# Weaving the single half tiles of a routed feed-forward layer on TensorE

## The chip, the core and the metric

The kernel runs on one core of a Trainium2 chip. The metric is the device time of one execution, in microseconds (us), from the first to the last thing that the core does. The engines are TensorE (PE: matmuls; PEld: loading its stationary operand), VectorE (DVE), ScalarE (ACT), GpSimd (POOL) and SyncE (SP, which here only issues DMAs). Each has its own sequencer and runs its own program; they meet at semaphores.

## What is computed

The reference is one transformer block over 4 x 1024 tokens of width 256: bucketed linear attention with a layer norm, then a feed-forward layer with one shared expert and the two best of 8 experts for each token, then a second layer norm. The feed-forward part is what the change touches:

```python
def _ffn(x, w1, b1, w2, b2):
    h = jax.nn.gelu(x @ w1.T + b1)
    return h @ w2.T + b2
...
logits = xf @ router_w.T + router_b
routing = jax.nn.softmax(logits, axis=-1)
sel_w, sel_idx = jax.lax.top_k(routing, TOP_K)
sel_w = sel_w / sel_w.sum(axis=-1, keepdims=True)
comb = jnp.zeros_like(routing).at[jnp.arange(U)[:, None], sel_idx].set(sel_w)
shared_out = _ffn(xf, shared_w1, shared_b1, shared_w2, shared_b2)
def body(acc, params):
    w1, b1, w2, b2, we = params
    return (acc + we[:, None] * _ffn(xf, w1, b1, w2, b2), None)
...
x = _layernorm(x + _L0_ffn_ref(x, ...), axis=-1)
```

The width of the layer is 256, that of its hidden part 1024, so a hidden row is 8 chunks of 128.

## The kernel before

The first 220 us or so are the attention, which also writes the token rows to DRAM and, for every token and each of its two experts, a row into a slot of that expert. What follows is a row of 56 feed-forward tiles, numbered `i`:

- tiles 0 to 10 (`HEAD`): 256 tokens each through the shared expert;
- tiles 11 to 41 (`FULL` = 31 of them, `n` = 0 to 30): 256 slot rows of one expert each;
- tiles 42 to 50 (`SINGLE` = 9, `n` = 31 to 39): what is left of each expert, half tiles of 128 slot rows, called singles;
- tiles 51 to 55 (from `TAIL`): the last 256-token tiles of the shared expert, in which the second layer norm of all tokens is done beside.

Values and weights are split into a high and a low bfloat16 part, and three products are added up. A tile is done in two layers. In the **first layer** (L637) each of the 8 chunks `f` takes 6 matmuls (3 products x 2 halves of the 256 inputs) of weights against the rows of the tile (`XT`) into the PSUM bank `H[f % 4]`: 256 columns wide in a full tile, 128 in a single. ScalarE applies gelu to the bank (L757) into `hf` and, for every two chunks, makes the high part `hh` (`high`, L745); VectorE makes the low part `hl` (`low`, L1019). In the **second layer** (L656) `hh` or `hl` is the stationary operand and 256 columns of the second weights stream past: 6 matmuls for each chunk in a full tile, 3 in a single, into the banks `Y[0]` and `Y[1]` (a single uses `Y[0]` alone).

VectorE then adds the bias row `b2` (L1047), multiplies by the gate (L1051), and GpSimd adds the rows to the residual rows in DRAM by an indirect DMA (`add_rows`, L1192); for this it takes row numbers and gates out of a small table of marks (`extract`, L1177 and L1180). Each `add_rows(n)` first waits until all adds before it have landed, because two tiles may hit the same row.

What sets the order around the change:

- TensorE does the first layer of a tile, waits for the bank pair (`s_yo`, count of output halves done) and for the low parts (`s_lo`), does the second layer, then the next tile. A chunk `f` of the first layer waits for gelu `f - 4` (`s_g`), since there are four banks.
- ScalarE waits in chunk `f` (even) for the low part that frees its `hf` buffer: `wait(act, s_lo, 4 * i + f // 2 - 1)`. In `high` at `g == 0` it waits until the tile before has left `hh` (`s_y`, count of tiles whose second layer is done).
- VectorE does `low` four times and then `outputs`, in that order, tile after tile.
- SP loads the rows of the tile two ahead when the first layer that used the buffer is done (L402, a transposing DMA), then the marks (L404), then the bias row (L436), which waits until the tile before the last has been output.
- After the slot tiles SP waits for all adds (`st_add`) before it loads the residual rows again: two for the own tiles (L428), then eleven (L498) for the layer norm, whose VectorE part (L1063, L1066, L1068, L1073) stands between the `low` calls of tiles 52 to 55. `outputs` of tile 51 (L1036) needs the first of these loads.
- The singles run in a loop of four rounds of two after the first one, which is written out. In the loop the numbers waited for are computed in registers too (L252, `ALU_OP`).

## Time and profile before

| | |
|---|---|
| three runs | 799.38, 799.85, 802.51 us; median 799.85 |
| the profiled execution, by its own clock | 801.53 us |
| its span in the trace | 799.7 us |
| TensorE | busy 760.8 us, 95% of the span |
| weight loads | 628.5 us, 79% |
| ScalarE, VectorE, GpSimd | 58%, 47%, 50% |
| DMA, mean | 133 GB/s |
| granted TensorE clock, mean | 0.988 of full speed |

The busy time of TensorE counts a matmul from its start to its modelled end, and matmuls overlap, so 95% does not say that the array is at its peak: what it can do in a stretch is read from the distance between matmuls.
### The profile page before, as it was taken

The page shows a single profiled execution, that of the slowest core. Times are in us where ns is not written, and L with a number is a line of the kernel's source. Part 1 is how long each engine was busy: PE and PEld are TensorE (multiplying, and loading weights), DVE is VectorE, ACT ScalarE, POOL GpSimd, SP SyncE. Part 2 cuts the span into 40 slices and gives each one's busy share as a digit, 9 for nine tenths or more (in the row PEclk, how much of TensorE's full clock was granted, in tenths as well). Part 3 has the DMA queues.
Part 4 walks back from the last instruction along what each step waited for, and adds up shares of the span by engine and source line. Part 5 has one row for each costly group of instructions (what it writes and reads, how often), then busy time and mean ns, then how long its engine had stood idle before and what let it go on. Part 6 is the DMA issues. An engine that isn't in the chain of part 4 may idle for free.

```text
span 799.7 us, 22790 instructions
## 1 busy us (share of the span) xinstructions
PE 760.8 (95%) x6493; PEld 628.5 (79%) x6509; DVE 373.6 (47%) x1025; ACT 463.5 (58%) x1045; POOL 400.0 (50%) x457
## 2 busy tenths in 40 slices
PE   5999999998799999999999999999999999989985
PEld 3777777776578888888888888888888886667874
DVE  4666666666683333333433433433333333323574
ACT  4787878786435555555555555555555555445564
POOL 2788888887148787033333333333333333222374
PEclk9999999999699999999999999999999999999998
DMA  7777686776369995343334444443434433323743
GB/s 229 250 227 256 231 261 238 238 248 180 110 175 256 280 273 161 79 61 60 60 59 60 66 66 66 66 56 57 59 61 64 66 54 55 52 40 53 225 135 104
DMA packets 135032, 106.64 MB, mean 133 GB/s; under 512 B 71376, under 2 KB 124368, under 8 KB 134992
## 3 DMA queue, kind: packets, MB, share of 16 engines
q1 hardware_dynamic: 121696, 88.37, 40.2%
q0 software_dynamic: 13296, 17.77, 13.5%
q8 instruction: 21, 0.34, 0.2%
q14 instruction: 19, 0.16, 0.1%
HBM read 49.73 MB, written 42.87 MB: 116 GB/s over the span
## 4 chain that ended last, share of the span: by engine, by line
PE 83%; DVE 7%; issue 4%; ACT 2%; POOL 2%; DMA 1%; SPq 0%; ACTq 0%; DVEq 0%; POOLq 0%
PE bank L637 31%; PE bank L656 30%; PE bank L550 8%; PE bank L541 5%; PE bank L610 3%; PE bank L600 3%; DVE region L1019 2%; ACT region L745 1%; PE bank L581 1%; DVE region L1063 1%; PE bank L561 1%; PE bank L570 1%; PE bank L576 1%; DMA const<-in_const 1%; ACT region L757 1%
## 5 line engine op out<-in xcount | busy, mean ns | idle before, releaser
L757 ACT ACTIVATE region<-bank,b 128x256 f32<-128x256 f32 (+1 forms) x448 | 203.2, 454 | 266.3 <-PE bank L637 218.5
L637 PE MATMUL bank<-region,weights 128*128 128x256 bf16 (+1 forms) x2688 | 300.8, 267 | 7.4 <-issue 5.8
L637 PEld LDWEIGHTS bank<-region,weights 128*128 (+1 forms) x2688 | 251.4, 98 | 52.4 <-issue 14.2
L656 PE MATMUL bank<-weights,region 128*128 (+1 forms) x2472 | 282.0, 273 | 5.5 <-DVE region L1019 4.6
L656 PEld LDWEIGHTS bank<-weights,region 128*128 128x128 bf16 x2472 | 237.2, 98 | 41.4 <-DVE region L1019 7.2
L1019 DVE TENSOR_TENSOR region<-region 128x512 bf16<-128x512 f32 (+1 forms) x224 | 146.2, 653 | 230.7 <-ACT region L745 228.5
L1192 POOL DMA_INDIRECT residual_rows<-region,row_slot x71 | 113.8, 1603 | 154.2 <-DVE region L1051 140.4
L745 ACT ACTIVATE region<-region 128x512 bf16<-128x512 f32 (+1 forms) x224 | 131.7, 588 | 1.8
L1177 POOL TENSOR_SCALAR row_slot<-mark,const 128x1 int32<-128x1 f32 x71 | 23.0, 330 | 122.1 <-DMA residual_rows<-region,row_slot 104.7
L1163 POOL DMA_INDIRECT slot_rows_split<-region,slot_i x64 | 69.1, 1080 | 18.1 <-issue 14.9
L550 PE MATMUL bank<-region 128*128 128x256 bf16 (+1 forms) x369 | 69.4, 332 | 8.5 <-DMA const<-in_const 7.8
L1123 POOL TENSOR_TENSOR weights<-region,weights 128x1152 f32 (+1 forms) x32 | 76.0, 2375 | 0.0
L1047 DVE TENSOR_TENSOR region<-bank,region 128x256 f32<-128x256 f32 x71 | 27.2, 420 | 80.5 <-PE bank L656 80.5
L550 PEld LDWEIGHTS bank<-region 128*128 128x128 bf16 x384 | 38.5, 106 | 26.4 <-DMA const<-in_const 7.4
L541 PE MATMUL bank<-region 128*128 128x136 f32 x256 | 46.2, 303 | 2.0 <-ACT region L722 1.4
L541 PEld LDWEIGHTS bank<-region 128*128 128x128 f32 x256 | 34.4, 191 | 16.5 <-issue 8.6
L728 ACT ACTIVATE weights<-region 128x1152 f32 (+1 forms) x32 | 37.3, 1164 | 0.2 <-DMA region<-in_ffn 0.2
L702 ACT ACTIVATE region<-region 128x256 f32<-128x256 f32 x32 | 13.3, 417 | 36.5 <-DVE region L814 36.5
L610 PE MATMUL bank<-region 128*128 128x256 f32 x128 | 33.0, 380 | 0.6 <-ACT region L696 0.6
L1129 POOL TENSOR_TENSOR region<-region,const 128x1 f32<-128x1 f32 x32 | 17.6, 551 | 28.6 <-DVE region L808 28.4
L1118 POOL TENSOR_TENSOR region<-region 128x256 bf16<-128x256 f32 x32 | 21.5, 671 | 16.6 <-ACT region L678 14.6
L792 DVE TENSOR_TENSOR region<-bank,const 128x272 f32<-128x272 f32 x60 | 26.5, 441 | 5.0 <-PE bank L541 3.9
(123 smaller groups left out, 575.5 us busy)
## 6 DMA issues: line engine op xcount, KB each, us to landing
region<-in_ffn SPq DMA_DIRECT2D x32, 576.0 KB, 4.1
slot_rows_split<-zero SPq DMA_DIRECT2D x31, 286.5 KB, 4.0
region<-token_rows_split SPq DMA_DIRECT2D x16, 512.0 KB, 6.4
region<-residual_rows SPq DMA_DIRECT2D x27, 256.0 KB, 5.4
region<-in_b SPq DMA_DIRECT2D x40, 128.0 KB, 3.2
region<-in_xT SPq DMA_DIRECT2D x16, 256.0 KB, 4.1
region<-in_x SPq DMA_DIRECT2D x32, 128.0 KB, 4.0
token_rows_split<-region SPq DMA_DIRECT2D x32, 128.0 KB, 3.8
```

Of the source, the lines that this page charges most:

```text
L541: mm = pe.matmul(ctx_ps[:, g, :], ek[k % 2][r][:, g * P:(g + 1) * P], vx[k % 2][:, g, :], start=(k == 0 and r == 0 and g == 0), stop=(k == ...
L550: mm = pe.matmul(out, xs[k % 2][:, xp * KC + c, :], wqkv[wp][:, c, lo:hi], start=(n == 0 and c == 0), stop=(n == len(terms) - 1 and c == K ...
L610: mm = pe.matmul(WO[:, 0:D], attnT[k % 2][:, g * P:(g + 1) * P], wout[:, g, :], start=(g == 0), stop=(g == KC - 1))
L637: mm = pe.matmul(H[f % 4][:, 0:halves * P], weights(part * ALL_W + c * FF + f * P, P), XT[p][:, xpart * KC + c, 0:halves * P], start=(m == ...
L656: mm = pe.matmul(Y[h][:, 0:D], src[:, f, h * P:(h + 1) * P], w2, start=(f == 0 and part == 0 and src is hh), stop=(f == FC - 1 and src is hl))
L728: act.activation(w_part(t, 0), stage[k % 2], ACT.Copy).then_inc(s_wh, 1)
L745: act.activation(hh[:, 2 * g:2 * g + 2, 0:halves * P], hf[g % 2][:, :, 0:halves * P], ACT.Copy)\
L757: act.activation(hf[f // 2 % 2][:, f % 2, 0:halves * P], H[f % 4][:, 0:halves * P], ACT.Gelu_apprx_tanh, bias=bias).then_inc(s_g, 1)
L1019: dve.tensor_tensor(hl[:, 2 * g:2 * g + 2, 0:halves * P], hf[g % 2][:, :, 0:halves * P], hh[:, 2 * g:2 * g + 2, 0:halves * P], ALU.subtrac ...
L1123: pool.tensor_tensor(w_part(t, 1), stage[k % 2], w_part(t, 0), ALU.subtract).then_inc(s_wl, 1)
L1163: pool.indirect_dma_start(slot_d, bass.IndirectOffsetOnAxis(ap=slot_i[:, c, k:k + 1], axis=0), sc_f[q][:, t, :], None).then_inc(st_sc[q], 16)
L1192: pool.indirect_dma_start(res_d, bass.IndirectOffsetOnAxis(ap=idx_s[p][:, h:h + 1], axis=0), yo[p][:, h, :], None, compute_op=ALU.add).the ...
```

## The change

TensorE no longer does a single's two layers one behind the other. Chunk `f` of the second layer of single `n` (`single_out`, 3 matmuls) is followed by chunk `f` of the first layer of single `n + 1` (`single_hidden`, 6 matmuls); the first single's first layer is put in the same way between the chunks of the second layer of the last full tile (`along`). The number of the expert is loaded one tile ahead. For this

- gelu buffer `hf`, `hh` and `hl` are used by halves: a single takes the columns 0 to 127 or 128 to 255 by its parity (`columns`);
- the output bank is `Y[n % 2]`;
- the rows are loaded into four half buffers `XS` (the two halves of the two `XT`), up to three singles ahead, with semaphores `ld_XS` of their own;
- VectorE does the four `low` of single `n` and then `outputs` of single `n - 1`;
- GpSimd's and SP's steps stay as they are but for the order of the loads, and the singles are written out on every engine, with constants to wait for, where a loop stood.

No matmul, activation or DMA is added or removed. The core of the diff:

```diff
+        XS = [XT[n % 2][:, :, n // 2 * P:(n // 2 + 1) * P] for n in range(4)]
...
-            tile(HEAD + FULL, (HEAD + FULL) % 2, FULL, 1)
-            with loop(eng, HEAD + FULL + 1, TAIL, 2) as i0:
-                for j in range(2):
-                    tile(i0 + j, (HEAD + FULL + 1 + j) % 2, i0 + (j - HEAD), 1)
+            singles()
+
+        def columns(n):
+
+            return slice(0, TILE) if n is None or not isinstance(n, int) or n < FULL else slice(n % 2 * P, n % 2 * P + P)
...
+            def load_single(q):
+
+                sp.wait_ge(s_h, 8 * (HEAD + FULL + (q - 3 if q >= 4 else q % 2 - 1)))
+                sp.dma_start_transpose(XS[q % 4], single_rows[q]).then_inc(ld_XS[q % 4], 16)
+
+            def load_single_mark(n, p):
+
+                sp.wait_ge(s_ext, 3 * (n - 1))
+                sp.dma_start(mark[p][:, 0:1, :], single_mark[n - FULL]).then_inc(ld_mark[p], 16)
...
+            load_single(0)
+            load_single(1)
+            for n in range(FULL, SLOT_TILES):
+                if n + 2 < SLOT_TILES:
+                    load_single(n + 2 - FULL)
+                load_single_mark(n, (HEAD + n) % 2)
+                load_b2(HEAD + n, n)
...
+            def single_hidden(n, base, f):
+
+                i, q = HEAD + n, n - FULL
+                if f == 0:
+                    pe.wait_ge(ld_XS[q % 4], 16 * (q // 4 + 1))
+                pe.wait_ge(s_g, 8 * i + f - 3)
+                for m, (part, xpart) in enumerate(terms):
+                    for c in range(KC):
+                        mm = pe.matmul(H[f % 4][:, 0:P],
+                                       W[:, bass.ds(base + (part * ALL_W + c * FF + f * P), P)],
+                                       XS[q % 4][:, xpart * KC + c, :],
+                                       start=(m == 0 and c == 0), stop=(m == len(terms) - 1 and c == KC - 1))
+                mm.then_inc(s_h, 1)
+
+            def single_out(n, base, f):
+
+                i = HEAD + n
+                if f == 0:
+                    pe.wait_ge(s_yo, 2 * (i - 1) if n > FULL else 2 * i)
+                if f % 2 == 0:
+                    pe.wait_ge(s_lo, 4 * i + f // 2 + 1)
+                for part, src in ((0, hh), (1, hh), (0, hl)):
+                    mm = pe.matmul(Y[n % 2][:, 0:D], src[:, f, columns(n)],
+                                   W[:, bass.ds(base + (part * ALL_W + KC * FF + f * D), D)],
+                                   start=(f == 0 and part == 0 and src is hh), stop=(f == FC - 1 and src is hl))
+                if f == FC - 1:
+                    mm.then_inc(s_y, 1)
+
+            def singles():
+
+                last, base = expert_base(FULL - 1), expert_base(FULL)
+                tile(HEAD + FULL - 1, (HEAD + FULL - 1) % 2, FULL - 1, base=last,
+                     along=lambda f: single_hidden(FULL, base, f))
+                following = expert_base(FULL + 1)
+                for n in range(FULL, SLOT_TILES):
+                    ahead = None
+                    for f in range(FC):
+                        single_out(n, base, f)
+                        if n + 1 < SLOT_TILES:
+                            single_hidden(n + 1, following, f)
+                        if f == FC // 2 and n + 2 < SLOT_TILES:
+                            ahead = expert_base(n + 2)
+                    base, following = following, ahead
...
-                    wait(act, s_y, i)
-                act.activation(hh[:, 2 * g:2 * g + 2, 0:halves * P], hf[g % 2][:, :, 0:halves * P], ACT.Copy)\
+                    wait(act, s_y, i - 1 if n is not None and isinstance(n, int) and n > FULL else i)
+                act.activation(hh[:, 2 * g:2 * g + 2, columns(n)], hf[g % 2][:, :, columns(n)], ACT.Copy)\
...
+            def singles():
+
+                tile(HEAD + FULL - 1, (HEAD + FULL - 1) % 2, FULL - 1)
+                for n in range(FULL, SLOT_TILES + 1):
+                    for g in range(4) if n < SLOT_TILES else ():
+                        low(HEAD + n, g, n)
+                    if n > FULL:
+                        outputs(HEAD + n - 1, (HEAD + n - 1) % 2, n - 1, None, 1)
```

TensorE, before: one chunk of the first layer of a single in the loop (L252 computes the number waited for, each L637 `ISA` an address, `x3` are three matmuls without one).

```order
L252 REGISTER_ALU
L637 ISA [waits s_g]
L637 MATMUL bank<-region,weights 128x128
L637 ISA
L637 MATMUL bank<-region,weights 128x128 x3
L637 ISA
L637 MATMUL bank<-region,weights 128x128
L637 ISA
L637 MATMUL bank<-region,weights 128x128
```

TensorE, the change: one chunk of both layers in the middle of the singles (L697 is the second layer, L683 the first, L631 the load of an expert's number, which stands once in a single).

```order
L697 ISA [waits s_lo]
L697 MATMUL bank<-weights,region 128x256
L697 ISA
L697 MATMUL bank<-weights,region 128x256 x2
L683 ISA [waits s_g]
L683 MATMUL bank<-region,weights 128x128
L683 ISA
L683 MATMUL bank<-region,weights 128x128 x3
L683 ISA
L683 MATMUL bank<-region,weights 128x128
L683 ISA
L683 MATMUL bank<-region,weights 128x128
```

A chunk of both layers is 9 matmuls with 6 register instructions among them; the register instruction for the number waited for (L252) is gone.

VectorE, the change, from the last full tile on (L1083 is `low`, L1111 and L1115 are the bias and the gate in `outputs`; the rows after go on in the same way).

```order
L1083 TENSOR_TENSOR region<-region 128x512 [waits s_hh] x4
L1111 TENSOR_TENSOR region<-bank4,region 128x256 [waits ld_b20,st_add,s_y]
L1111 TENSOR_TENSOR region<-bank5,region 128x256
L1115 TENSOR_SCALAR region<-region,gate_slot1 128x256 [waits s_yb,s_ext]
L1115 TENSOR_SCALAR region<-region,gate_slot1 128x256 [waits s_yb]
L1083 TENSOR_TENSOR region<-region 128x2x128 [waits s_hh] x8
L1111 TENSOR_TENSOR region<-bank5,region 128x256 [waits st_add,ld_b21,s_y]
L1115 TENSOR_SCALAR region<-region,gate_slot0 128x256 [waits s_yb,s_ext]
L1083 TENSOR_TENSOR region<-region 128x2x128 [waits s_hh] x4
```

The first `low` of the singles stands behind both output halves of the last full tile, whose second layer already has the first single's first layer between its chunks; the output of a single stands behind all four `low` of the next.

## Rows read from the trace of the kernel before

**Rows 1.** The page: the chain that ended last, by engine.

```profile
PE 83%; DVE 7%; issue 4%; ACT 2%; POOL 2%; DMA 1%; SPq 0%; ACTq 0%; DVEq 0%; POOLq 0%
```

**Rows 2.** Windows: the nine singles, the tail.

```profile
core 0: us, PE busy (x) PEld busy (x) DVE busy (x) ACT busy (x) POOL busy (x), PEclk, DMA share, GB/s
659.28:733.30 74.02, 67.29 (x650) 49.52 (x648) 22.82 (x56) 35.49 (x108) 20.82 (x26) 1.00 0.33 52
733.30:799.70 66.40, 54.29 (x482) 46.07 (x479) 38.03 (x129) 37.10 (x76) 31.85 (x32) 0.96 0.48 142
```

**Rows 3.** Timeline of PE: start us, us, engine, line, op, count, [idle before].

```profile
648.70 5.40 PE L637 MATMUL bank<-region,weights 128*128 128x256 bf16 x48
653.94 5.50 PE L656 MATMUL bank<-weights,region 128*128 x48
659.28 4.11 PE L637 MATMUL bank<-region,weights 128*128 128x128 bf16 x48
...
717.73 4.73 PE L637 MATMUL bank<-region,weights 128*128 128x128 bf16 x48 [0.92 <-issue]
725.83 4.73 PE L637 MATMUL bank<-region,weights 128*128 128x128 bf16 x48 [0.47 <-issue]
730.66 2.81 PE L656 MATMUL bank<-weights,region 128*128 x24
733.30 5.40 PE L637 MATMUL bank<-region,weights 128*128 128x256 bf16 x48
```

**Rows 4.** Waits of PE in the singles, 659.28 to 733.3: us, times, longest.

```profile
PE bank L637 <- issue: 5.8, 8, 1.0
```

**Rows 5.** Line L637, 659.27 to 659.86: durations in ns, first and last start us.

```profile
L637 PE MATMUL bank<-region,weights x11: 219/219/219, 659.3 to 659.8; 128*128 128x128 bf16 x11
L637 PEldq FUSED_REGOPS  x4: 46/46/46, 659.3 to 659.6; - x4
```

**Rows 6.** Line L637, 660.02 to 663.10, chunks 3 to 8 of the first single.

```profile
L637 PEldq FUSED_REGOPS  x24: 46/46/46, 660.0 to 663.1; - x24
```

**Rows 7.** Lines L625 and then L252, 657.9 to 659.2: loading an expert's number.

```profile
L625 PEldq TENSOR_LOAD <-expert_i x1: 304/304/304, 658.1 to 658.1; - x1
...
L252 PEldq EVENT_SEMAPHORE  x1: 51/51/51, 658.8 to 658.8; - x1
```

**Rows 8.** Timeline of DVE behind the last full tile.

```profile
659.48 0.76 DVE L1047 TENSOR_TENSOR region<-bank,region 128x256 f32<-128x256 f32 x2 [1.94 <-PE bank L656]
660.15 0.61 DVE L1051 TENSOR_SCALAR region<-region,gate_slot 128x256 f32<-128x256 f32 x2
661.58 0.43 DVE L1019 TENSOR_TENSOR region<-region 128x256 bf16<-128x256 f32 x1 [0.82 <-ACT region L745]
```

**Rows 9.** Timeline of all engines, from the last single into the tail.

```profile
718.73 1.63 POOL L1192 DMA_INDIRECT residual_rows<-region,row_slot  x1 [2.96 <-DVE region L1051]
...
723.18 0.32 POOL L1177 TENSOR_SCALAR row_slot<-mark,const 128x1 int32<-128x1 f32 x1 [2.82 <-issue]
...
731.72 0.43 DVE L1019 TENSOR_TENSOR region<-region 128x256 bf16<-128x256 f32 x1 [0.28 <-ACT region L745]
...
733.70 0.42 DVE L1047 TENSOR_TENSOR region<-bank,region 128x256 f32<-128x256 f32 x1 [1.56 <-PE bank L656]
...
735.37 1.56 POOL L1192 DMA_INDIRECT residual_rows<-region,row_slot  x1 [6.40 <-DVE region L1051]
...
740.01 1.09 SPq L428 DMA_DIRECT2D region<-residual_rows  x2
...
743.98 0.76 DVE L1036 TENSOR_TENSOR region<-bank,region 128x256 f32<-128x256 f32 x2 [2.15 <-PE bank L656]
...
746.97 0.69 DVE L1019 TENSOR_TENSOR region<-region 128x512 bf16<-128x512 f32 x1 [2.23 <-ACT region L745]
```

**Rows 10.** Landing of line L498's loads, and issues by line, 640 to 745.

```profile
DMA to landing us min/median/max: 4.8/5.4/6.3
...
region<-slot_rows_split SPq DMA_TRANSPOSE x9, 2.7
```

More of the change, by code:

```diff
@@ L298, in build, with ffn_tiles @@
         out_v = out_d.rearrange("(t h p) n -> t p h n", h=2, p=P)
-        def ffn_tiles(eng, tile, first, before_slots=lambda: None):
+        def ffn_tiles(eng, tile, first, singles, before_slots=lambda: None):
             first(tile)
@@ L654, in tile @@
                         w2 = weights(part * ALL_W + KC * FF + f * D, D)
-                        for h in range(halves):
+                        for h in range(2):
                             mm = pe.matmul(Y[h][:, 0:D], src[:, f, h * P:(h + 1) * P], w2,
@@ L666, in first @@
                 tile(2, 0, None)
-            ffn_tiles(pe, tile, first, lambda: pe.wait_ge(s_experts, 1))
+            ffn_tiles(pe, tile, first, singles, lambda: pe.wait_ge(s_experts, 1))
             tail_tiles(pe, lambda i, p: tile(i, p, None))
@@ L775, in first @@
                 tile(2, 0, None)
-            ffn_tiles(act, tile, first, lambda: act.wait_ge(s_experts, 1))
+            def singles():
+                for n in range(FULL - 1, SLOT_TILES):
+                    tile(HEAD + n, (HEAD + n) % 2, n)
+            ffn_tiles(act, tile, first, singles, lambda: act.wait_ge(s_experts, 1))
             for j in range(N_FFN - TAIL):
@@ L1074, in shifts, with tile, singles @@
                     .then_inc(s_shift2, 1)
-            def tile(i, p, n, halves=2, between={}, own=None):
+            def tile(i, p, n, between={}, own=None):
                 for g in range(4):
-                    low(i, g, halves)
+                    low(i, g)
                     for part in between.get(g, ()):
                         part()
-                outputs(i, p, n, own, halves)
+                outputs(i, p, n, own)
+            def singles():
+                tile(HEAD + FULL - 1, (HEAD + FULL - 1) % 2, FULL - 1)
[4 more added lines that the diff above has]
+                        outputs(HEAD + n - 1, (HEAD + n - 1) % 2, n - 1, None, 1)
             def first(tile):
@@ L1093, in first @@
                 tile(2, 0, None)
-            ffn_tiles(dve, tile, first)
+            ffn_tiles(dve, tile, first, singles)
             for j in range(N_FFN - TAIL):
@@ L1182, in add_rows @@
             def add_rows(n, p, then_halves=2, halves=2):
-                wait(pool, st_add, 32 * n if halves == 2 else added(n) if isinstance(n, int) else 16 * (n + FULL))
+                wait(pool, st_add, 32 * n if halves == 2 else added(n))
                 if then_halves:
@@ L1201, in _ @@
             add_rows(FULL - 1, (HEAD + FULL - 1) % 2, 1)
-            add_rows(FULL, (HEAD + FULL) % 2, 1, 1)
-            with loop(pool, FULL + 1, SLOT_TILES - 2, 2) as n0:
-                for j in range(2):
-                    add_rows(n0 + j, (HEAD + FULL + 1 + j) % 2, 1, 1)
-            add_rows(SLOT_TILES - 2, (TAIL - 2) % 2, 1, 1)
-            add_rows(SLOT_TILES - 1, (TAIL - 1) % 2, 0, 1)
+            for n in range(FULL, SLOT_TILES):
+                add_rows(n, (HEAD + n) % 2, int(n + 1 < SLOT_TILES), 1)
             for m in range(len(pairs) + 1):
```

71 lines of the change are left out of this document (33 added, 38 removed).

## The prediction, made before the change was run

> **What bounds the kernel.** I read the chain of waits first: 83% of it is TensorE and only 4% "issue" [rows 1]. So a saving has to come out of TensorE's own time. The windows then tell the stages apart: in the 74.02 us of the nine singles TensorE is busy for 67.29 us at a full granted clock (1.00, the 2.4 GHz level), while VectorE and ScalarE are busy for less than half of them [rows 2]. The timeline of TensorE gives the lengths. The last full slot tile takes 653.94 - 648.70 = 5.24 us for its first layer, 48 matmuls of 256 columns, so 0.109 us for each [rows 3]. A single has half of that in columns, yet its first layer takes 4.11 us where it is written out and 4.73 us in the loop [rows 3], and the nine together 733.30 - 659.28 = 74.02 us, 8.22 us each. Its second layer, 24 matmuls of 256 columns, takes 733.30 - 730.66 = 2.64 us [rows 3], the same 0.109 us for each. So the second layer goes at the array's pace and the first does not.
>
> What holds the first layer is seen in two short stretches. When TensorE comes out of a full tile with work queued up, 11 matmuls of 128 columns start within 0.56 us, 0.056 us apart: that is what the array can do [rows 5]. After that the register instructions set the pace: 24 of them, four for each chunk, from 660.0 to 663.1, so about 0.131 us for one and 0.52 us for a chunk whose six matmuls need 6 x 0.056 = 0.34 us of the array [rows 6]. In the second layer a chunk has two register instructions (0.26 us) and 3 x 0.109 = 0.33 us of matmuls, so there the array is the slower of the two. Between singles the expert's number is loaded while nothing is queued: idle "issue" time of 5.8 us in eight places [rows 4].
>
> **Why weaving can help.** A chunk of both layers has six register instructions, 6 x 0.131 = 0.79 us, and 0.33 + 0.34 = 0.66 us of array work. TensorE's sequencer can run on to the slow-to-issue first layer while the array works at the second. Then a chunk costs the larger number, 0.79 us, where the written-out single costs 4.11 / 8 + 0.33 = 0.84 us and the loop 4.73 / 8 + 0.33 = 0.92 us [rows 3]. The gain is thus not the whole overlap: the sequencer becomes the bound.
>
> **The sum**, from 648.70 (first layer of the last full slot tile) to the start of the tail, 84.60 us before [rows 3]:
> - Two experts' numbers are now loaded ahead of that tile. One load holds the sequencer from 658.1 to 658.8, 0.7 us [rows 7], and hides behind queued matmuls; I take the second as not hidden: 0.7 us (0 to 0.7).
> - First layer: 5.24 us, unchanged.
> - Its second layer with the first single's first layer woven in: 8 x (6 x 0.109 + 6 x 0.056) = 7.9 us. The array sets this pace, since six register instructions need only 0.79 of the 0.99 us.
> - The handover. ScalarE's first `high` of the first single waits for the full tile's second layer, and VectorE does both output halves of that tile before the first `low`. Of the full tile, the output begins 659.48 and ends 660.15 + 0.61 = 660.76, that is 1.59 us after the last second-layer matmul's start (659.28 - 0.11) [rows 3, 8]. Now that matmul starts 0.44 us before the end of the woven stretch (six first-layer matmuls follow it), so the outputs end 1.15 us after it; a `low` of 0.43 us [rows 8] and a tenth or two for TensorE to wake make 1.8 us of idle array. Bounds: 1.3 us, if `low` overlapped the outputs, and 2.5 us, if ScalarE and VectorE answer each other once more before the second chunk. Before, this tile had no such wait: the next first layer covered it.
> - Eight stages of second layer of `n` with first layer of `n + 1`: 48 x 0.131 = 6.3 us each, plus two plain semaphore waits of about 0.1 us, plus in seven of them 0.7 us for a number that is now loaded in the middle, where the sequencer has no lead to hide it. 7 x 7.2 + 6.5 = 56.8 us. Bounds per register instruction: 0.110 us, if array and sequencer were both at the array's 0.66 us per chunk, and 0.148 us, the loop's 4.73 / 32 [rows 3].
> - The last single's second layer alone: 2.6 us.
>
> Together 0.7 + 5.2 + 7.9 + 1.8 + 56.8 + 2.6 = 75.1 us, **9.5 us less**.
>
> One part gives some back. Outputs of a single now stand behind the next single's four `low`. The last of these ends 732.15 in the last single, 1.49 us after the second layer began (733.30 - 2.64) [rows 3, 9]. The last but one single's output so begins 1.55 us into the last second layer; its add is issued 735.37 - 733.70 = 1.67 us later; the next may go 723.18 - 718.73 = 4.45 us after that, and the last add lands 740.01 - 735.37 = 4.64 us after its issue [rows 9]. With 0.3 us between them that is 12.6 us after the last second layer's start, 10.0 us into the tail, against 740.01 - 733.30 = 6.7 us before. The first residual load then lands at most 743.98 - 740.01 = 3.97 us later [rows 9], 13.9 us into the tail; with the 0.76 us of the output VectorE is free at 14.7, where its next `low` started at 746.97 - 733.30 = 13.7 us before [rows 9]. That `low` is on the chain. I take **1.0 us lost**; bounds are 0, if the load lands in 3 us, and 2.5 us, if it takes the 5.4 us of the eleven loads behind it [rows 10].
>
> At no cost I put the row loads: now up to three singles ahead, the tightest one (second single) starts with the end of the last full tile's first layer and has 8 us for a landing of 2.7 us [rows 10]. SP's queue puts it ahead of marks and bias rows, which are wanted later still. GpSimd's ring of add, landing and extraction (4.45 us plus some 1.3 us for extraction and wake-up) is 5.8 us, under the stage's 7.2. ScalarE's 35.5 us and VectorE's 22.8 us of work in 74 [rows 2] fit in 60.
>
> The profiled execution took 801.53 us by its own clock; 801.53 - 8.5 = 793.0. It ran 1.68 us over the median of the runs, so for the median I say **791.4 us**.
>
> **A rule beside the trace.** The 11 matmuls within 0.56 us show 0.056 us for a 128-column matmul with its weight load [rows 5]. The Trainium skill ("TensorE: Matmul & The Clock Gate", section "Back-to-back issue gap") states some 81 ns for a sustained stream of such pairs. By it a stage would need 8 x (0.327 + 0.486) = 6.5 us of array instead of 6.3 of sequencer, the woven full tile 9.1 instead of 7.9, and the total would be 794.3. The trace's stretch is short but clean, so I keep its number.
>
> **The rivals.**
> - *The layers do not overlap* (0.12). If the lead that the sequencer gains in three long matmuls is too short, each first-layer matmul goes on costing what it does written out, 4.11 / 48 = 0.086 us [rows 3]. A stage is then 8 x (0.327 + 0.514) = 6.7 us instead of 6.3 and the woven tile 9.3 instead of 7.9: 3.5 + 1.4 us back, 796.3 us. A register pace of 0.148 us gives 48 x 0.017 x 8 = 6.5 us back, 797.9 us. For it: the fast stretch came after a long lead, out of 256-column matmuls. Against: in front of the first single, three register instructions were through before the array needed them.
> - *The array sets the pace* (0.06). If the register instructions ran on while matmuls are queued and cost nothing, a stage falls to GpSimd's ring, 5.8 us: 7 x 1.4 + 0.7 = 10.5 us more off, 781 us. Against it stands the pace of 0.131 us with no array work waiting [rows 6].
> - *Slower: each change of layer stalls the sequencer* (0.08). Between the two groups of register instructions (last at 659.6, next shown at 660.0, with one in between, since a single has 32) two intervals took 0.4 us where 0.26 is the pace [rows 5, 6]: 0.14 us too much, shortly after the change from second to first layer. If each of the 8 x 16 changes cost that, it is 18 us, 809 us. It turns the sign at 8.5 / 128 = 0.066 us for a change, and is a measurable loss from 0.1 us. Against: the other changes of layer, at the pace of the row, show nothing between the end of one layer and the start of the next but the waits named.
>
> **How the numbers follow.** A measurement here can tell 0.5%, 4.0 us, from no change. The forecast has 0.70 with 788 to 795 us (the bounds of handover, number loads and tail, and 0.124 to 0.139 us for a register instruction), and 0.04 goes to the same mechanism with a gain just over 4 us. With the array's 0.06 that makes 0.80 for faster, 0.12 for within 0.5%, 0.08 for slower. The range 786 to 797 us holds the forecast and the first half of the case without overlap.
>
> **What would show it.** Right: the timeline of TensorE shows the start of the tail about 9.5 us earlier; stages of 7.2 us in which register instructions are 0.13 us apart; a wait of 1.8 us for VectorE's `low` ahead of the first single's second layer and none later; idle "issue" near each number's load; the last add some 10 us into the tail, and a first `low` of tile 52 about 1 us late. Wrong: stages under 6 us (the array), over 7.7 us with long gaps behind each change of layer, waits of TensorE for gelu, row loads or outputs within the stages, or a tail longer by more than 2.5 us.

## The result, and the profile after

The changed kernel takes **790.5 us** (median of 4 runs, 788.9 to 791.6) against 799.7 us for the kernel before on the same chip: ratio 0.988, 95% interval 0.985 to 0.991. In a second session it took 789.8 us against 800.5, ratio 0.986 (0.984 to 0.988). The forecast was 791.4 us. The total was well met, but that hides two mis-sized steps and a gain that belongs to none of the terms. The profiled execution took 791.41 us, with a span of 789.5 us.

The page after: the table of the engines (busy us, share of the span, instructions), and the chain that ended last, by engine.

```profile
PE 754.0 (96%) x6508; PEld 625.3 (79%) x6509; DVE 372.1 (47%) x1025; ACT 465.4 (59%) x1045; POOL 398.4 (50%) x457
...
PE 85%; DVE 7%; issue 3%; POOL 2%; ACT 2%; DMA 1%; SPq 0%; DVEq 0%; POOLq 0%; ACTq 0%
```

TensorE's share of the chain rose from 83% [rows 1] to 85%, "issue" fell from 4% to 3%: as before, only TensorE's own time could be won. The timeline of TensorE shows where (start us, us, engine, line, operation, count, idle before; L650 and L669 are the layers of a full tile, L683 and L697 first and second layer of a single; rows left out repeat the pattern).

```profile
643.64 5.40 PE L669 MATMUL bank<-weights,region 128*128 x48
649.40 5.43 PE L650 MATMUL bank<-region,weights 128*128 128x256 bf16 x48 [0.36 <-issue]
654.67 0.82 PE L669 MATMUL bank<-weights,region 128*128 x6
655.33 0.50 PE L683 MATMUL bank<-region,weights 128*128 128x128 bf16 x6
655.66 0.82 PE L669 MATMUL bank<-weights,region 128*128 x6
...
661.60 0.82 PE L669 MATMUL bank<-weights,region 128*128 x6
663.33 0.60 PE L683 MATMUL bank<-region,weights 128*128 128x128 bf16 x6 [0.92 <-ACT region L816]
664.68 0.51 PE L697 MATMUL bank<-weights,region 128*128 x3 [0.75 <-DVE region L1083]
...
671.88 0.51 PE L697 MATMUL bank<-weights,region 128*128 x3
...
676.60 0.52 PE L697 MATMUL bank<-weights,region 128*128 x3 [0.58 <-issue]
...
721.62 2.81 PE L697 MATMUL bank<-weights,region 128*128 x24
724.26 5.40 PE L650 MATMUL bank<-region,weights 128*128 128x256 bf16 x48
```

Read against the sum of the prediction:

| stretch | forecast | measured | from |
|---|---|---|---|
| second number load | 0.7 | 0.5 | 649.40 - 643.64 = 5.76, where 5.24 is the array's time |
| first layer of the last full tile | 5.24 | 5.27 | 654.67 - 649.40 |
| woven full tile | 7.9 | 7.9 | to the array's end of it, about 662.6; a chunk is 0.99 |
| handover | 1.8 | 2.1 | 664.68 less that end; two waits, 0.92 and 0.75 |
| eight stages | 56.8 | 56.9 | 721.62 - 664.68; the lengths are 7.20, 7.11, 7.25, 7.24, 7.17, 7.20, 7.15 and 6.62 |
| last second layer | 2.6 | 2.64 | 724.26 - 721.62 |

The same distance that took 84.6 us before [rows 3] now takes 724.26 - 649.40 plus the 0.5 of the load, 75.4 us: 9.2 us less, where the sum said 9.5.

Windows of the woven full tile, the first and the second stage (us, then each engine's busy time, granted clock, DMA share):

```profile
649.40:661.60 12.20, 12.20 (x132) 11.09 (x133) 3.89 (x8) 6.66 (x15) 3.65 (x3) 1.00 0.42 63
664.68:671.88 7.20, 7.20 (x72) 6.18 (x73) 2.12 (x5) 5.01 (x16) 3.60 (x4) 0.76 0.50 75
671.88:678.99 7.11, 6.52 (x75) 5.18 (x73) 2.39 (x6) 4.44 (x13) 1.63 (x1) 1.00 0.37 55
```

In the second stage TensorE counts as busy for 6.5 of 7.1 us with a free clock, yet its 72 matmuls need 8 x (0.327 + 0.336) = 5.3 us of array. A record of a 128-column matmul lasts 0.219 us [rows 5], though the next can start 0.056 us after it. So "busy" in this column also covers the time by which the next matmul is late, as long as it starts before the record of the last one ends.

Finally the row loads and adds. The tail's first us, all engines:

```profile
724.62 1.63 POOL L1265 DMA_INDIRECT residual_rows<-region,row_slot  x1 [0.48 <-POOL gate_slot L1253]
...
728.69 1.56 POOL L1265 DMA_INDIRECT residual_rows<-region,row_slot  x1 [2.44 <-DMA residual_rows<-region,row_slot]
...
733.02 0.91 SPq L436 DMA_DIRECT2D region<-residual_rows  x2
...
736.21 0.76 DVE L1100 TENSOR_TENSOR region<-bank,region 128x256 f32<-128x256 f32 x2 [3.41 <-DMA region<-residual_rows]
...
737.93 0.69 DVE L1083 TENSOR_TENSOR region<-region 128x512 bf16<-128x512 f32 x1 [0.97 <-ACT region L803]
```

The last add is issued 728.69 - 724.26 = 4.4 us into the tail and the residual load at 8.8, where 10.0 was forecast. VectorE waits 3.41 us for it, but the `low` behind comes 737.93 - 724.26 = 13.67 us into the tail, the same as before [rows 9]. Nothing was lost in the tail.

### The profile page after: what moved, and what is told of

It is laid out like the page before. It is cut to its first block, busy times and chain, and to the rows that moved or that the text cites. A ratio compares the mean times of both kernels' runs of the same rounds, so it can differ in the third digit from the quotient of the medians.

```text
span 789.5 us, 22426 instructions
## 1 busy us (share of the span) xinstructions
PE 754.0 (96%) x6508; PEld 625.3 (79%) x6509; DVE 372.1 (47%) x1025; ACT 465.4 (59%) x1045; POOL 398.4 (50%) x457
## 3 DMA queue, kind: packets, MB, share of 16 engines
q0 software_dynamic: 13296, 17.77, 13.7%
## 4 chain that ended last, share of the span: by engine, by line
PE 85%; DVE 7%; issue 3%; POOL 2%; ACT 2%; DMA 1%; SPq 0%; DVEq 0%; POOLq 0%; ACTq 0%
PE bank L650 28%; PE bank L669 27%; PE bank L559 8%; PE bank L550 5%; PE bank L697 4%; PE bank L683 3%; PE bank L619 3%; PE bank L609 3%; DVE region L1083 2%; PE bank L590 1%; DVE region L1127 1%; PE bank L570 1%; ACT region L803 1%; PE bank L579 1%; DMA const<-in_const 1%
## 5 line engine op out<-in xcount | busy, mean ns | idle before, releaser
L816 ACT ACTIVATE region<-bank,b 128x256 f32<-128x256 f32 (+1 forms) x448 | 202.8, 453 | 251.3 <-PE bank L650 186.8
L669 PE MATMUL bank<-weights,region 128*128 (+1 forms) x2256 | 257.6, 273 | 4.4 <-DVE region L1083 4.3
L650 PE MATMUL bank<-region,weights 128*128 128x256 bf16 x2256 | 259.2, 276 | 1.5 <-issue 0.4
L1083 DVE TENSOR_TENSOR region<-region 128x512 bf16<-128x512 f32 (+1 forms) x224 | 146.1, 652 | 230.3 <-ACT region L803 230.3
L650 PEld LDWEIGHTS bank<-region,weights 128*128 (+1 forms) x2256 | 219.7, 99 | 35.5 <-issue 5.1
L669 PEld LDWEIGHTS bank<-weights,region 128*128 128x128 bf16 x2256 | 218.0, 98 | 35.0 <-DVE region L1083 7.2
L803 ACT ACTIVATE region<-region 128x512 bf16<-128x512 f32 (+1 forms) x224 | 131.7, 588 | 5.5 <-PE bank L669 3.7
L559 PE MATMUL bank<-region 128*128 128x512 bf16 (+1 forms) x384 | 70.3, 335 | 8.3 <-DMA const<-in_const 8.3
L1236 POOL DMA_INDIRECT slot_rows_split<-region,slot_i x64 | 66.3, 1036 | 18.1 <-issue 14.9
L1111 DVE TENSOR_TENSOR region<-bank,region 128x256 f32<-128x256 f32 x71 | 27.1, 419 | 69.5 <-PE bank L669 68.8
L697 PE MATMUL bank<-weights,region 128*128 x216 | 37.0, 283 | 4.2 <-issue 3.3
L683 PE MATMUL bank<-region,weights 128*128 128x128 bf16 x432 | 39.4, 223 | 0.9 <-ACT region L816 0.9
L683 PEld LDWEIGHTS bank<-region,weights 128*128 x432 | 31.9, 99 | 6.9 <-issue 1.5
```

The source lines that it names most:

```text
L559: mm = pe.matmul(out, xs[k % 2][:, xp * KC + c, :], wqkv[wp][:, c, lo:hi], start=(n == 0 and c == 0), stop=(n == len(terms) - 1 and c == K ...
L650: mm = pe.matmul(H[f % 4][:, 0:TILE], weights(part * ALL_W + c * FF + f * P, P), XT[p][:, xpart * KC + c, :], start=(m == 0 and c == 0), s ...
L669: mm = pe.matmul(Y[h][:, 0:D], src[:, f, h * P:(h + 1) * P], w2, start=(f == 0 and part == 0 and src is hh), stop=(f == FC - 1 and src is hl))
L683: mm = pe.matmul(H[f % 4][:, 0:P], W[:, bass.ds(base + (part * ALL_W + c * FF + f * P), P)], XS[q % 4][:, xpart * KC + c, :], start=(m == ...
L697: mm = pe.matmul(Y[n % 2][:, 0:D], src[:, f, columns(n)], W[:, bass.ds(base + (part * ALL_W + KC * FF + f * D), D)], start=(f == 0 and par ...
L803: act.activation(hh[:, 2 * g:2 * g + 2, columns(n)], hf[g % 2][:, :, columns(n)], ACT.Copy)\
```

## The experiments

Each ran beside the kernel before on the same chip; ratios are to that. Four lengths are read from TensorE's timeline of each: **approach** (start of tile 40 to start of tile 51, the first of the tail: two full tiles and all singles), **tail** (start of tile 51 to start of tile 55), **end** (start of tile 55 to the last instruction) and one **stage** (where nothing is woven, one single). The numbers of the tiles are those of the section on the kernel before.

| kernel | us | ratio (95%) | approach | tail | end | stage |
|---|---|---|---|---|---|---|
| before | 799.7 | 1 | 95.1 | 46.34 | 20.06 | 8.2 |
| the change | 790.5 | 0.988 (0.985 to 0.991) | 85.9 | 46.32 | 18.87 | 7.2 |
| written out, not woven | 794.7 | 0.992 (0.991 to 0.994) | 90.2 | 46.32 | 18.86 | 7.7 |
| woven, fixed addresses | 776.6 | 0.970 (0.967 to 0.972) | 70.8 | 47.97 | 18.86 | 5.3 |
| written out, fixed addresses | 784.5 | 0.979 (0.977 to 0.981) | 79.6 | 46.31 | 18.88 | 6.5 |
| one more address per chunk | 799.0 | 0.997 (0.996 to 0.999) | 94.0 | 46.35 | 18.89 | 8.2 |
| gelu ahead of `high` | 790.0 | 0.986 (0.984 to 0.989) | 85.7 | 46.34 | 18.87 | 7.3 |
| short handover | 790.3 | 0.987 (0.984 to 0.989) | 85.2 | 46.33 | 18.87 | 7.2 |
| numbers in tiles 11, 12 | 787.5 | 0.983 (0.981 to 0.986) | 81.1 | 46.34 | 18.89 | 6.5 |
| both of these | 787.5 | 0.983 (0.981 to 0.985) | 80.6 | 46.32 | 18.86 | 6.5 |
| numbers in tile 2 | 786.5 | 0.983 (0.981 to 0.984) | 80.4 | 46.31 | 18.87 | 6.5 |
| tile 2 and short handover | 786.0 | 0.982 (0.980 to 0.984) | 79.7 | 46.34 | 18.89 | 6.5 |

### How much is weaving, how much is writing out?

The kernel before with its loops over singles written out on every engine:

```diff
-            with loop(eng, HEAD + FULL + 1, TAIL, 2) as i0:
-                for j in range(2):
-                    tile(i0 + j, (HEAD + FULL + 1 + j) % 2, i0 + (j - HEAD), 1)
+            for i in range(HEAD + FULL + 1, TAIL):
+                tile(i, i % 2, i - HEAD, 1)
...
```

> The kernel before with the singles written out instead of looped, nothing woven. Theory (register instructions set TensorE's pace; the loop's extra ones, L252 and the branch, cost their time too): a single falls from 8.22 us to 4.1 + 2.6 + about 0.8 us for the number and the waits, 7.5 to 7.7 us, so 4 to 6 us off, 794 to 796 us. More than half of what the change brought would then be the writing out. Rival (the gain is the weaving; the loop's overhead is hidden): 8.1 us for a single and 799 us.

Its timeline of TensorE (L635 first, L654 second layer):

```profile
657.85 4.05 PE L635 MATMUL bank<-region,weights 128*128 128x128 bf16 x48
661.91 2.98 PE L654 MATMUL bank<-weights,region 128*128 x24
...
665.66 4.35 PE L635 MATMUL bank<-region,weights 128*128 128x128 bf16 x48 [0.77 <-issue]
...
727.00 5.40 PE L635 MATMUL bank<-region,weights 128*128 128x256 bf16 x48
```

(727.00 - 657.85) / 9 = 7.68 us for a single where it was 8.22. The approach is 4.9 us shorter, and the change is 4.3 us shorter again. So of the 9.2 us a little over half comes from singles that are no longer in a loop; weaving, net of the handover and the second number, gives the rest. Of the 0.61 us that each of the eight looped singles got shorter, 0.38 us shows in its first layer (4.35 us against 4.73 [rows 3]), where the instruction for the number to wait for (L252) stands. That instruction and the branch of the loop went together, so their shares are not shown apart.

### Is it the sequencer that paces the stages?

The change, with the weights of the singles at addresses fixed at build time:

```diff
             def expert_base(n):
+                if isinstance(n, int) and n >= FULL:
+                    return (n - FULL) % EXPERTS * EW
...
```

This leaves out the routing of the singles: they go through the wrong experts, so the results are wrong, while the number and the shapes of the matmuls stay the same. The address instructions and the number loads go together.

> The change with constant weight addresses in the singles (expert n - 31 modulo 8 instead of the routed one), so without register instructions and number loads there; the work is the same otherwise. Theory: a stage of 7.2 us falls to the next bound, GpSimd's ring of about 5.8 us or the array's 5.3 us: 779 to 781 us, at the lowest 775. Rival (matmuls and weight loads at change of layer set the pace, not register instructions): stages stay at 6.5 us or more and the time over 785 us.

Windows of one of its stages, and its indirect adds in the singles (GpSimd's timeline):

```profile
672.63:677.93 5.30, 5.30 (x76) 5.03 (x73) 2.39 (x6) 4.32 (x14) 2.23 (x4) 1.00 0.56 86
```

```profile
676.52 1.63 POOL L1270 DMA_INDIRECT residual_rows<-region,row_slot  x1 [0.18 <-POOL gate_slot L1258]
...
681.56 1.64 POOL L1270 DMA_INDIRECT residual_rows<-region,row_slot  x1 [0.18 <-POOL gate_slot L1258]
...
686.86 1.63 POOL L1270 DMA_INDIRECT residual_rows<-region,row_slot  x1 [0.18 <-POOL gate_slot L1258]
```

The stage falls from 7.2 to 5.30 us (the first, behind the handover, to 5.79), and there TensorE's array is busy without a gap: the 5.3 us that 24 x 0.109 + 48 x 0.056 gives. The expectation for this kernel rested on the prediction's 5.8 us for GpSimd's ring; that was wrong. The adds start 5.04 and 5.30 us apart. Each of these follows 0.18 us behind GpSimd's own extraction, so the ring itself turns in this time and has little room left; but TensorE waits for nothing in these seven stages, so the array sets their pace.

The other direction, one address instruction more in each chunk of the first layer of a single:

```diff
-                                       W[:, bass.ds(base + (part * ALL_W + c * FF + f * P), P)],
+                                       W[:, bass.ds((other[0] if (m, c) == (1, 0) else base) +
+                                                    (part * ALL_W + c * FF + f * P +
+                                                     (2 * q + 2 if (m, c) == (1, 0) else 0)), P)],
...
```

> The change with one register instruction more in each first-layer chunk of the singles: one of the six matmuls takes its weights from an address of its own (the expert of tile 41 with a small shift, so that product is a wrong one). Theory: 64 chunks of the eight stages x 0.124 to 0.131 us = 8 us more, 798 to 799 us, stages of 8.2 us; nothing more in the woven full tile, where the array sets the pace. Rival (array-bound stages): no change, 790.5 us.

```profile
672.06:680.29 8.23, 7.53 (x73) 5.65 (x73) 2.48 (x7) 4.29 (x13) 2.04 (x3) 1.00 0.38 48
```

The first layer in this stage has 40 register instructions where it had 32, and 48 matmuls as before. The stage grows from 7.11 to 8.23 us in this windows row, and the approach by 8.2 us: 0.128 us for each of the 64 instructions in the eight stages, the pace of [rows 6]. Added alone, or taken away together with the number loads, address instructions move the stage while the matmuls stay the same.

### Does weaving bring anything once addresses are free?

The fixed addresses (and so the wrong experts again) without weaving:

```diff
                 if n is None:
                     base = EXPERTS * EW
+                elif isinstance(n, int) and n >= FULL:
+                    base = (n - FULL) % EXPERTS * EW
...
```

> The singles written out, not woven, with constant weight addresses as in the run beside it. Theory: the first layer shrinks to 8 x 0.34 = 2.7 us, but then ScalarE's 8 gelus and 4 high parts (4.6 us) and the low parts behind them are in the open, so a single costs some 7 us, over 1 us more than woven with the same addresses. Rival (only register instructions ever held the singles): 2.7 + 2.6 = 5.4 us, as fast as woven.

One of its singles on TensorE (L637 first, L656 second layer):

```profile
664.84 2.84 PE L637 MATMUL bank<-region,weights 128*128 128x128 bf16 x48
667.52 0.82 PE L656 MATMUL bank<-weights,region 128*128 128x256 bf16 x6
668.64 0.83 PE L656 MATMUL bank<-weights,region 128*128 128x256 bf16 x6 [0.31 <-DVE region L1019]
669.96 1.53 PE L656 MATMUL bank<-weights,region 128*128 128x256 bf16 x12 [0.49 <-DVE region L1019]
671.33 2.84 PE L637 MATMUL bank<-region,weights 128*128 128x128 bf16 x48
```

A single takes 6.5 us, not the 5.3 of the woven one: when the first layer takes 2.7 us, ScalarE and VectorE can't finish the halves of `h` in time, and the second layer waits for `low` (L1019) twice in each single, 7.2 us in all nine. Woven, the same `low` has a whole stage. So weaving covers two things, the slow issue and the chain through ScalarE and VectorE; in the kernel with computed addresses only the first is seen, as there the other engines have time anyway.

### The handover

ScalarE's fourth gelu of the first single stands behind its first `high`, which waits for the last full tile's second layer. The change, with that gelu put first:

```diff
-                    if f % 2 == 0 and f:
+                    first_single = isinstance(n, int) and n == FULL
+                    if f % 2 == 0 and f and not (first_single and f == 2):
                         high(i, f // 2 - 1, n)
+                    if first_single and f == 3:
+                        high(i, 0, n)
```

> The change with one order turned: in the first single ScalarE does its fourth gelu ahead of the first high part, which waits for the full tile's second layer. Theory (the wait of 0.9 us ahead of the first single's last chunk is this gelu, stuck behind the high part; but VectorE's outputs and low part end at 664.07, so most of the handover stays): that wait vanishes, the second layer of the first single starts 0.4 to 0.5 us earlier, 790.0 us. Rival (the wait is ScalarE being late with its work): the wait stays, no change.

In the change the handover reads so (timeline of ScalarE and VectorE; L816 is the gelu, L803 `high`, L1083 `low`, L1111 and L1115 the output):

```profile
662.46 0.76 DVE L1111 TENSOR_TENSOR region<-bank,region 128x256 f32<-128x256 f32 x2 [4.20 <-PE bank L669]
662.52 0.42 ACT L803 ACTIVATE region<-region 128x256 bf16<-128x256 f32 x1 [3.71 <-PE bank L669]
662.84 0.35 ACT L816 ACTIVATE region<-bank,b 128x128 f32<-128x128 f32 x1
663.13 0.61 DVE L1115 TENSOR_SCALAR region<-region,gate_slot 128x256 f32<-128x256 f32 x2
663.65 0.42 DVE L1083 TENSOR_TENSOR region<-region 128x256 bf16<-128x256 f32 x1
```

With the order turned TensorE's wait for ScalarE is gone, yet its second layer starts only 0.26 us earlier, as VectorE's outputs and `low`, which end at 664.07 in the change, come when they came. What shrinks is the time from the end of that `low` to the first matmul of the second layer: 664.68 - 664.07 = 0.6 us in the change, 664.11 - 663.77 = 0.34 us with the gelu first. This link alone is worth 0.2 us of the approach. The version with both links, where the first single gets an output bank of its own, so that VectorE can do the outputs after the first `low`:

```diff
...
-                tile(HEAD + FULL - 1, (HEAD + FULL - 1) % 2, FULL - 1)
+                for g in range(4):
+                    low(HEAD + FULL - 1, g)
+                low(HEAD + FULL, 0, FULL)
+                outputs(HEAD + FULL - 1, (HEAD + FULL - 1) % 2, FULL - 1)
```

> The change with the handover made short: the order of ScalarE as in gelu_first, the first single's second layer in a free PSUM bank (so that it need not wait for the full tile's outputs), and VectorE's first low part of the single ahead of those outputs. Theory: 2.1 us of lost array time fall to about 0.9, so 789.3 us; if the idle time brought the half clock, the clock stays full, but that alone changes nothing, since register instructions set the pace. Rival (the half clock cost time too): 787.5 us or less.

The second layer starts 1.1 us earlier, but the first stage takes 7.7 instead of 7.2 us, probably since the outputs that were put off have to be done in it, though no run separates this; 0.7 us is left, about half of what was expected. In total time it can't be told from the change (0.987 and 0.988).

The two also answer a question on the clock. The same ten microseconds in the change, and in the short handover:

```profile
662.00:672.00 10.00, 8.33 (x83) 6.82 (x82) 3.73 (x10) 6.23 (x19) 3.61 (x4) 0.83 0.38 56
```

```profile
662.00:672.00 10.00, 8.21 (x92) 6.36 (x90) 3.76 (x11) 5.93 (x19) 3.38 (x3) 1.00 0.44 66
```

### The numbers, moved to where the array is behind

Four each of the experts' numbers loaded in the second layers of full tiles 11 and 12, then with the short handover as well:

```diff
+                if isinstance(n, int) and n < 2:
+                    def along(f):
+                        if f % 2:
+                            m = FULL + 4 * n + f // 2
+                            early[m] = expert_base(m)
...
```

> The change with the experts' numbers of eight singles loaded in the second layers of tiles 11 and 12, where the array is behind, and kept in registers. Theory (a number's load costs the sequencer 0.7 us wherever it has no lead): seven stages fall from 7.2 to 6.5 us and the 0.5 us ahead of the last full tile goes, with at most 0.5 us lost in tiles 11 and 12: 785 to 786 us. Rival (a load in a stage hides behind matmuls queued): no change.

> Numbers loaded early and the short handover together. Theory: the two add up, 5.2 + 1.2 us less than the change, 784 us, stages of 6.5 us. Rival (GpSimd's ring or the output chain takes over below 7 us): 785.5 us or more, with TensorE waiting for outputs.

Stages of 6.4 to 6.6 us, as expected, with the one whose number is still loaded in place (the ninth number isn't among the eight) at 7.2:

```profile
671.74:678.18 6.44, 6.44 (x73) 5.17 (x72) 2.39 (x6) 4.34 (x13) 1.63 (x1) 1.00 0.39 43
```

The approach gives 4.8 us, and the total only 3. That at most 0.5 us would be lost where the loads went was wrong: from the start of tile 10 to that of tile 40 it takes 1.2 us (and 1.6 us with the short handover) more, all of it at tiles 11 and 12. With both parts 784 us were expected and 787.5 measured, no less than with the numbers alone: the approach got 0.5 us shorter, the stretch from tile 10 to tile 40 some 0.3 us longer. The ninth number needs a place too, so all nine were loaded in tile 2, one in each chunk and a second one in the last, with and without the short handover:

```diff
+                if isinstance(i, int) and i == 2:
+                    def along(f):
+                        if f == 0:
+                            pe.wait_ge(s_experts, 1)
+                        early[FULL + f] = expert_base(FULL + f)
...
```

> The change with all nine numbers of the singles loaded in the second layer of tile 2, a tile of the shared expert with constant addresses, where the sequencer has nothing else to compute. Theory (the 1.2 us lost by loading them in tiles 11 and 12 came from sequencers already loaded with address instructions): nothing lost outside, stages of 6.5 us in all eight, from tile 40 to the tail 80.4 us against 85.86; 784.8 us. Rival (nine registers held, or the wait for the numbers in tile 2, cost elsewhere): over 786 us.

> numbers_tile2 with the short handover. Theory: 0.5 us less again, 784.3 us, ratio to the kernel before 0.981. Rival (the handover's gain is taken back in the first stage, as in both_parts): equal to numbers_tile2.

Tile 2 of the last one on TensorE (L678 is the second layer with the loads, L659 the first layer of the next tile):

```profile
239.29 1.58 PE L678 MATMUL bank<-weights,region 128*128 128x256 bf16 x12
241.11 4.19 PE L678 MATMUL bank<-weights,region 128*128 128x256 bf16 x36 [0.24 <-issue]
246.25 5.41 PE L659 MATMUL bank<-region,weights 128*128 128x256 bf16 x48 [0.95 <-issue]
```

Tile 2 takes 246.25 - 234.05 = 12.2 us where it takes 10.7 in the change, 1.5 us more, of which 0.24 + 0.95 us are idle time; but no stage holds a load any more. Both kernels came out 1.7 us above what was expected, by about that loss. **786.0 us**, ratio 0.982 (0.9800 to 0.9836), is the lowest median here; the change, run beside it, has 0.986 (0.9844 to 0.9877), so the intervals do not touch. From the version without the short handover (786.5 us, 0.9807 to 0.9844) it can't be told.

### Where does the other microsecond come from?

The span fell from 799.7 to 789.5 us, by more than the 9.2 us of the singles, and the tail gave nothing. The table shows the rest: the **end** took 20.06 us before and 18.87 in the change, and no part of the diff touches it. (Tile 40 starts 0.2 us later, so that 9.2 + 1.2 - 0.2 = 10.2 us.) Both kernels again, unchanged:

> The kernel before, unchanged, with a profile once more. In its first profile the last tile took 20.06 us from its first matmul to the end, where eight other kernels took 18.86 to 18.89 with the same code there; its VectorE had waited 1.84 us for a store to land. Theory (that wait was one of its execution, not of the kernel): 18.9 us now and a span near 798.5 us. Rival (the looped singles cause it): 20.1 us again.

> The change, unchanged, timed in the same rounds as the others of this call, for a ratio against the kernel before on the same chip. Theory: the distance from the start of tile 40 to the tail is 9.2 us shorter, nothing else moves, so a ratio of 0.9885; if the 1.2 us at the end belong to the change as well, 0.987.

The end is long again in the kernel before: 20.46 us. That contradicts the theory, an accident of one execution: it comes with the kernel before. VectorE's last output in that run, and in the change run beside it:

```profile
790.88 0.76 DVE L1036 TENSOR_TENSOR region<-bank,region 128x256 f32<-128x256 f32 x2 [2.24 <-DMA out<-region]
```

```profile
780.83 0.76 DVE L1100 TENSOR_TENSOR region<-bank,region 128x256 f32<-128x256 f32 x2 [0.64 <-PE bank L669]
```

What it waits for is the store of its buffer's last contents. The DMA view over those microseconds, of the kernel before (786.3 to 787.0) and then of the change (777.9 to 781.0), both from the later profiles (queue, kind: packets, MB, share; issue: count, KB, us to landing):

```profile
q8 instruction: 1, 0.02, 16.1%
...
out<-region SPq DMA_DIRECT2D x1, 256.0 KB, 4.4
```

```profile
out<-region SPq DMA_DIRECT2D x1, 256.0 KB, 2.4
```

In the kernel before an instruction fetch, one packet of some 16 KB, falls into the store, which lands in 4.4 us (4.0 in the first profile) instead of 2.4. In the twelve profiles of other kernels the fetch comes 7 to 10 us earlier, where it finds other stores, and the end takes 18.86 to 18.89 us. The slow store moves with the fetch. The store issued 1.3 us before tile 55 shows it the other way round: in the kernel before no fetch is near, and it lands in 2.6 us; in the change one falls into it (DMA view of 769.3 to 771.1):

```profile
q8 instruction: 1, 0.02, 3.9%
...
out<-region SPq DMA_DIRECT2D x1, 256.0 KB, 3.8
```

There the delay finds slack. The kernel with the singles written out has the short end too. So in the profiled executions some 1.2 us of the change's gain are a matter of where in the program the fetches fall. That the fetch delays the store is argued from their going together in fourteen profiles; no run moved the fetch alone.

## The prediction, step by step

**What bounds the singles: right.** The sequencer, by the address instructions of its matmuls: 7.2 us for a stage was forecast, 7.11 to 7.25 measured; 6.5 for the last, 6.62 measured. Fixed addresses and the added one show it from both sides. The rival in which the layers don't overlap falls, as the woven full tile took 7.9 us and not 9.3; so does the one in which each change of layer stalls, as a stage has 16 changes and with fixed addresses still takes just the array's 5.3 us. The rival with the array as the bound would have needed stages under 6 us without that edit. The sum has a slip here that changes nothing: 7 x 7.2 + 6.5 is 56.9, not 56.8.

**The rule beside the trace: the trace's number was the right one.** 24 matmuls of 256 columns at 0.109 us leave 2.68 of the 5.30 us for 48 of 128 columns, 0.056 us each, now over whole stages and not only over 11 matmuls [rows 5]. By the some 81 ns that the Trainium skill states for back-to-back pairs ("TensorE: Matmul & The Clock Gate", section "Back-to-back issue gap") such a stage would take at least 6.5 us, an estimate from that figure; the measured 5.30 us doesn't bear it out.

**Number loads: right.** 0.7 us in seven stages: without them the stages fell to 6.5. The second one ahead cost 0.5, within its bounds of 0 to 0.7.

**The handover: mis-sized in its last link.** 2.1 us, not 1.8. Outputs and `low` ran as forecast: the `low` ended 664.07 - 662.6 = 1.5 us behind the woven stretch, where 1.15 + 0.43 = 1.6 was reckoned. But from there to the second layer's first matmul it took 0.6 us, where "a tenth or two" was allowed. A part of this goes with a link that the prediction missed: behind `high` on ScalarE stands a gelu that TensorE still needed for its last first-layer chunk, the wait of 0.92 us "<-ACT". With the gelu first, 0.34 us is left; why that is still more than a tenth or two stays open. The prediction named waits for gelu as a sign against it only within the stages, and there were none.

**The tail: 1.0 us forecast, 0 measured; this step failed.** Three terms were each too long. The last add began a microsecond sooner than forecast, at 4.4 us into the tail; SP saw it landed at 8.8 instead of 10.0; and the load took 736.21 - 733.02 = 3.2 us instead of the 3.97 taken from [rows 9]. The mechanism is real: with fixed addresses the last residual load goes out at 717.33 and VectorE waits for it beyond the slack, and the tail takes 47.97 us instead of 46.32 us. Its timeline:

```profile
707.05 5.40 PE L652 MATMUL bank<-region,weights 128*128 128x256 bf16 x48
...
713.75 1.56 POOL L1270 DMA_INDIRECT residual_rows<-region,row_slot  x1 [2.42 <-DMA residual_rows<-region,row_slot]
...
717.33 0.91 SPq L436 DMA_DIRECT2D region<-residual_rows  x2
...
721.71 0.76 DVE L1105 TENSOR_TENSOR region<-bank,region 128x256 f32<-128x256 f32 x2 [6.13 <-DMA region<-residual_rows]
```

There the add is 6.7 us into the tail and the residual has landed at 14.7; in the change it is at 4.4 and 12.0, which with the output's 0.76 us is inside the 13.7 of the `low`.

**GpSimd's ring: 5.8 us forecast, 5.0 to 5.3 measured.** It only bore on the rival with the array, which would have come out near 777 us, as the fixed addresses did, rather than at 781.

**The sum.** The approach came out 0.3 us longer than forecast, the tail 1.0 us shorter, and the end 1.2 us shorter for a reason that the sum doesn't have. For the profiled execution 793.0 us was forecast and 791.41 measured. The forecast for the median was only 0.9 us too high, and that is in part luck: 1.68 us had been taken off for the distance from the profiled execution to the median, which is 0.9 us in the change.

## What to carry to other kernels

Count the address instructions of a stream of short matmuls, here about 0.13 us each, and compare the sum with the array's time; the larger one was the stage here. Weaving a phase that is slow to issue into one that is not helps down to that larger one, and writing a loop out may be worth as much as the weaving. When a large part of a gain can't be found in the stretch that was edited, compare untouched stretches of the two traces as well before it is credited to the edit.

## What was not expected of the hardware

- After the handover, in which TensorE was idle for 0.92 and 0.75 us, the granted clock was 0.76 on average over the first stage; from 665.53 to 668.71 it was 0.50, the 1.2 GHz level, and the two chunks up to 668.07 took 1.27 us each. The stage still took 7.20 us, like all others but the last: once the clock was back chunks took 0.66 us, the array's own pace, where later stages have some 0.8, so the address instructions had run on meanwhile. In the run with the short handover the clock stayed at 1.00, and the approach is shorter by no more than its earlier start less its longer first stage, 1.1 - 0.5 us. What the array lost at half speed it made up afterwards, as the sequencer was the bound.
- Number loads in a second layer of a full tile are hidden only in part: four in every other chunk, or nine in eight chunks, lost 1.2 to 1.6 us in all.
- One instruction fetch beside a store of 256 KB goes with a landing of 3.8 to 4.4 instead of 2.4 to 2.6 us, as above.
